# Probabilities times values in four column tiles of 32 in place of two of 64

### Which function is being tuned?

```python
def attention(x, ctx, heads, mask):            # x: 16 x 256 x 256, ctx: 16 x 77 x 256
    q = split(layernorm(x) @ w_q + b_q, heads) # layer 0: 16 heads of 16; layer 1: 8 heads of 32
    k = split(ctx @ w_k + b_k, heads)
    v = split(ctx @ w_v + b_v, heads)
    p = softmax(q @ k.T + mask)                # 256 x 77 for each head and sequence
    return concat(p @ v)                       # the product that the change touches
x = x + tanh(g0) * (attention(x) @ w_out + b_out)   # layer 1 has no w_out
x = x + tanh(g1) * experts(layernorm(x))            # each row goes to its best of 8 experts
```

### What does the change do?

Each product of one head's probabilities with its values is cut into four column tiles of 32 in place of two of 64. Each tile loads 32 columns of the stationary operand, streams the same values and writes its own 32 partitions of PSUM. Nothing else is changed; the constant had no other use.

```diff
-H64 = P // 2
+CT = P // 4
...
                         for k in range(HG):
                             h = (u % 2) * 8 + g * HG + k if L == 0 else g * HG + k
-                            for t in range(2):
-                                rows = slice(t * H64, (t + 1) * H64)
+                            for t in range(4):
+                                rows = slice(t * CT, (t + 1) * CT)
                                 ins = pe.matmul(ps[rows, 6, h * (d + 1):(h + 1) * (d + 1)], pt_sb[g][:, k, rows],
                                                 vaug[:, h * (d + 1):(h + 1) * (d + 1)], start=True, stop=True)
                     ins.then_inc(A["av_ps", L], 1)
```

### What did one profiled run look like?

One profiled execution on the slowest core, in us unless ns is written; L12 is line 12 of the kernel. 1 busy time (PEld: TensorE's weight loads), 2 busy tenths in 40 slices (PEclk: granted clock), 3 DMA queues, 4 the chain that ended last, 5 costly groups with the idle time before them and its releaser, 6 DMA issues. The chain is left out here.

```text
span 1092.8 us, 27487 instructions
## 1 busy us (share of the span) xinstructions
PE 949.8 (87%) x8376; PEld 807.5 (74%) x8377; DVE 637.3 (58%) x1874; ACT 459.5 (42%) x1088; POOL 311.3 (28%) x523
## 2 busy tenths in 40 slices
PE   4899999999999828999999999868998889819995
PEld 3678777777777627999999999736777777717774
DVE  1667777777777643323322332136999999835562
ACT  1344444444444304444454444323443444306663
POOL 3111222232222222322222222110133333236774
PEclk9999999999999958999999999957999999759998
DMA  6112211232211022111111010021122222032331
GB/s 194 52 53 88 86 61 61 67 110 66 61 61 51 21 73 67 40 35 30 37 36 38 29 33 28 5 74 38 51 70 69 69 69 57 21 102 82 102 99 38
DMA packets 57103, 66.16 MB, mean 61 GB/s; under 512 B 12894, under 2 KB 50903, under 8 KB 57056
## 3 DMA queue, kind: packets, MB, share of 16 engines
q1 hardware_dynamic: 48176, 46.77, 15.1%
q0 software_dynamic: 6816, 16.86, 4.3%
q10 hardware_dynamic: 2064, 1.98, 0.6%
HBM read 45.69 MB, written 21.72 MB: 62 GB/s over the span
## 5 line engine op out<-in xcount | busy, mean ns | idle before, releaser
L950 PEld LDWEIGHTS ps<-scratch 128*128 128x128 f32 x1560 | 186.6, 195 | 17.4 <-issue 8.3
L950 PE MATMUL ps<-scratch 128*128 128x128 f32 x1560 | 193.6, 280 | 3.9 <-ACT scratch L664 2.7
L961 PE MATMUL ps<-w2sb,scratch 128*128 x780 | 184.7, 383 | 0.5 <-ACT scratch L672 0.5
L961 PEld LDWEIGHTS ps<-w2sb,scratch 128*128 128x128 f32 x780 | 141.8, 190 | 22.7 <-issue 2.0
L672 ACT ACTIVATE scratch<-ps,b1T 128x128 f32<-128x128 f32 x390 | 109.4, 379 | 115.2 <-PE ps L961 115.2
L756 PE MATMUL ps<-scratch 128*128 128x308 f32 x384 | 125.0, 450 | 22.9 <-DVE scratch L1037 20.9
L421 POOL TENSOR_TENSOR scratch<-scratch,eps 128x1 f32<-128x1 f32 (+1 forms) x142 | 26.6, 187 | 414.3 <-DVE scratch L1017 148.0
L1321 DVE TENSOR_SCALAR scratch<-scratch 128x256 f32<-128x256 f32 x78 | 32.3, 414 | 151.8 <-PE ps L936 136.9
L781 PEld LDWEIGHTS ps<-scratch 77*64 77x64 f32 x3072 | 98.9, 139 | 27.0 <-issue 22.5
L553 ACT ACTIVATE scratch<-ps 77x512 f32<-77x512 f32 x192 | 103.3, 588 | 35.9 <-PE ps L765 34.7
L781 PE MATMUL ps<-scratch 77*64 77x17 f32 (+1 forms) x3072 | 108.8, 217 | 2.0 <-DVE scratch L1079 1.1
(11 more groups left out here) (141 smaller groups left out, 1304.7 us busy)
## 6 DMA issues: line engine op xcount, KB each, us to landing
scratch<-slot_rows SPq DMA_DIRECT2D x78, 129.0 KB, 2.1
w1sb<-in_L_ffn_w_dram SPq DMA_DIRECT2D x16, 512.0 KB
w2sb<-in_L_ffn_w_dram SPq DMA_DIRECT2D x16, 512.0 KB
xres<-in_x_dram SPq DMA_DIRECT2D x16, 256.0 KB
xres<-x_between_layers SPq DMA_DIRECT2D x16, 256.0 KB
scratch<-in_ctx_dram SPq DMA_DIRECT2D x32, 77.0 KB
w1sb<-in_L_ffn_W_dram SPq DMA_DIRECT2D x16, 128.0 KB, 2.2
w2sb<-in_L_ffn_W_dram SPq DMA_DIRECT2D x16, 128.0 KB, 2.1
```

The source lines that it names most:

```text
L950: ins = pe.matmul(ps[:, 2 * r + n // 4, (n % 4) * P:(n % 4 + 1) * P], w1_tile[:, k, n * P:(n + 1) * P], f_xT[:, k, :], start=(k == 0), sto ...
L961: ins = pe.matmul(ps[:, 6, 0:D], f_hT[:, k, :], flat(w2sb[:, bass.ds(e * KC + k, 1), :]), start=False, stop=(k == KC - 1))
```

### What were the times without the change?

| what | value |
|---|---|
| median of 3 runs | 1091.91 us (1090.69 to 1094.23) |
| profiled execution | 1094.92 us, its span 1092.8 us |
| mean granted TensorE clock | 0.941 of full speed |
| TensorE matmul busy | 949.8 us (87%), 8376 instructions |
| TensorE weight load busy | 807.5 us (74%), 8377 instructions |
| VectorE busy | 637.3 us (58%) |
| ScalarE busy | 459.5 us (42%) |
| GpSimd busy | 311.3 us (28%) |
| L781 matmuls, all | 108.8 us busy, x3072, mean 217 ns |
| L781 weight loads, all | 98.9 us busy, x3072, mean 139 ns |

### Did it help?

The kernel now needs 1.1% less time.

With four tiles of 32 the kernel takes 1079.33 us (median of 4 runs, 1075.78 to 1082.38) against 1091.3 us beside it (median of 4). The ratio is 0.9887 with a 95% interval of 0.9847 to 0.9927: about 12 us or 1.1% faster. The forecast was 1069 us, so the direction was right and the gain about half of what was forecast. Counted with a threshold of 2%, which the gain stays under, the outcome is "same", to which the prediction gave 0.11, and not "faster", to which it gave 0.78.

The account below looks back on a forecast made before the run. The prediction took TensorE as the fullest engine in both attention stages; of 38 us saved there about 60% would arrive, 17 us in layer 0 plus 6 in layer 1, 23 in all, from about 1092 to 1069 us, range 1053 to 1092.

Parts of the forecast that it names:

- Tiles at once: Attention products on TensorE: both column tiles work at once, a pair of tiles repeating every 56 ns.
- Size of the saving: Attention products: 30 to 34 ns for four tiles together, 0.4 us less a unit, 38 us of TensorE over 96 units.
- A fixed cost of a round: Attention products: 56 ns is fixed per round whatever the width, time stays near 1092 us; outcome same given 0.11.
- a limit of issue: Attention products: issue at 28 ns limits small instructions, 0.9 us more a unit, about 1160 us; outcome slower given 0.11.
- Share of the saving that arrives: Attention stages: 65% of TensorE's saving reaches the end in layer 0 (17 us), 50% in layer 1 (6 us).

### Why the gain came, and why it was half of the forecast

**Main cause.** The four column tiles of 32 load and multiply side by side, and so a unit's products occupy TensorE for 0.74 us in place of 1.11. That saves 37 us of TensorE time. Only the products of units 0 and 1 of each batch of layer 0 lie on the path: they come ahead of the key projection, whose end lets VectorE start on the masked keys that the next scores need. With four tiles for these two units alone, layer 0 up to the end of batch 14 takes 308.1 us, as in the changed kernel (308.2) and 9.3 us less than before (317.5); with four tiles for units 2 and 3 alone it takes 317.5 us. Layer 1 adds 1.2 us, from its last two products: its steady pace, nine residuals in 63.2 to 63.5 us, is the same with four alternating tiles, with two, with four in a row on one tile and with one piece of 128. The median fell from 1091.3 to 1079.33 us.

**Tiles at once: right.** The prediction read from the 20 ns stretches before, in which two loads start together and the next two some 50 ns later, that column tiles work at once. When the loops were swapped so that four products in a row used the same tile, with the very same instructions, loads came every 20.4 ns in place of 8.4, a unit took 1.50 us, and the kernel 1100.07 us. The gain is in the alternation.

The Trainium skill, TensorE: Matmul & The Clock Gate, in its part on packing small matmuls, says that tiles run concurrently with starts about 4 ns apart. The trace agrees that they overlap; its spacing is 8.4 ns for a load and multiply pair of 32 columns.

**Size of the saving: right.** The forecast was 30 to 34 ns for a round of four tiles and 0.4 us a unit, 38 us in all. Measured were 34 ns, 0.37 us and 37 us of TensorE busy time (949.8 to 912.6).

**A fixed cost of a round, and a limit of issue: not met.** The first rival said that 56 ns belonged to a round and not to its width; the round fell to 34 ns. The Trainium skill, TensorEngine Tiling, Instruction Overhead, puts about 60 cycles on a matmul however few columns it moves; at 2.4 GHz, the level granted in layer 0, that is an estimate of 25 ns. The measured spacings are shorter, 20.4 ns on one tile and 8.4 ns over four, and the measurement decides. (These count the trace's records, of which each product has two; counted by products they are 41 and 17 ns, and the second is still below.) The second rival, a stream limited to one pair in 28 ns by its issue, would have made the kernel about 1160 us; the pairs came every 8.4 ns.

**Share of the saving that arrives: wrong in both layers, and this is the step that failed.** The prediction let 65% of the saving arrive in layer 0 and 50% in layer 1, with no working for either share beyond that TensorE was the fullest engine and that it waits at times, and came to 17 and 6 us. It should have been about 10 and 1. That the time still fell inside its range owes something to a range that reached up to the time before.

- In layer 0 TensorE was busy 147.30 of 160 us, and I took a full engine for a bounding one. A layer of one fixed order has a path that alternates: TensorE from the routing transposes to the key projection, VectorE for the masked keys, and so on. What a faster product gives depends on where it stands. Those of units 2 and 3 stand between the TensorE step that VectorE starts from (the key projection for the one, the scores for the other) and TensorE's wait for VectorE, and the wait took what they saved (0.70 to 1.07 us behind unit 3, for 0.37 us saved). The trace before had shown both waits: up to the end of batch 14, 11.4 us in front of the scores and 9.5 us in front of the routing transposes, 14 waits each. The prediction named waits for VectorE in general, but didn't ask which product ends in front of which wait.
- The share does not follow how full TensorE is: with a unit's products at 0.74, 1.11, 1.50 and 1.86 us, layer 0 up to the end of batch 14 took 308.2, 317.5, 328.6 and 334.1 us with TensorE busy 88, 93, 96 and 98% of it, and each step was 43 to 49% of the change in TensorE's busy time.
- In layer 1 I read VectorE from a window of 680 to 870 us: 129.12 of 190 us, 68%. That window begins with the end of layer 0's experts and the start of layer 1: in its first 75 us VectorE was busy 24.7 us, in the other 115 us 104.4. In the steady part VectorE was as full as TensorE, 91% against 92%. The kernel before, 755 to 900 us:

```profile
755.00:900.00 145.00, 133.01 (x1409) 108.33 (x1405) 131.61 (x393) 59.99 (x117) 41.77 (x69) 1.00 0.23 66
```

TensorE stood still for 12 us there, of which 8.5 us were waits for VectorE, while VectorE waited 1.4 us for TensorE. The kernel after, with the window moved by 13 us:

```profile
742.00:887.00 145.00, 126.39 (x2114) 100.62 (x2105) 131.74 (x392) 59.96 (x116) 41.95 (x69) 1.00 0.23 66
```

TensorE gave up 6.6 us in this stretch and VectorE's share didn't move, 131.61 and 131.74 us: the layer didn't run faster. As in layer 0 the saving went into waits, here mostly for ScalarE. TensorE's waits in the same two stretches, before and then after:

```profile
PE ps L756 <- DVE scratch L1037: 7.2, 11, 0.8
PE ps L725 <- ACT scratch L532: 3.5, 8, 0.5
PE ps L709 <- DVE scratch L1024: 1.3, 3, 0.4
```

```profile
PE ps L756 <- DVE scratch L1037: 7.8, 11, 1.0
PE ps L725 <- ACT scratch L532: 3.7, 8, 0.5
PE ps L737 <- ACT scratch L538: 3.2, 11, 0.3
PE ps L825 <- ACT scratch L569: 2.1, 9, 0.2
PE ps L709 <- DVE scratch L1024: 1.6, 3, 0.5
```

They grew by 6.4 us for the 6.6 us saved. With the mask addition left out in layer 1, which took 24 us from VectorE, the layer shortened by 11 us (201.6 to 190.3), but its pace was again the same with two and with four tiles (nine residuals in 58.96 and 58.97 us). Over the whole layer the four tiles came out 4.4 us ahead, of which 3.2 us fall where the run with two tiles had a granted clock near 0.5 and the other 1.00.

**What isn't settled.** Of the 14.3 us by which the profiled span is shorter, 1.8 us arise before the first changed product runs, and come and go between runs. Of the 10.7 us that units 0 and 1 save up to the end of batch 14 (29 units of 0.37 us), 9.3 us arrive; 1.1 us of the rest stand in the wait in front of the scores (12.5 us in place of 11.4). In the batch read there, VectorE went straight from a routing step to the masked keys, 1.28 us after TensorE began the projection of the values, where it had started after 1.17 us: the masked keys have begun to wait for VectorE itself. In layer 1 it stays open whether VectorE's load or the length of the chain through it sets the pace, and why the granted clock fell in one run and not in the other.

### What carries over to other kernels?

Before pricing a cheaper step of a fixed order, find the next wait behind it on its own engine, and then the step from which the awaited work starts. If the cheaper step lies between the two, its saving goes into the wait, however full the engine is; if it lies ahead of both, the saving can pass through. Read a stage's busy shares from a window of its steady part alone. Before a difference between two traces is put down to the change, compare their pace step by step and the granted clock beside it. Where products are narrow, cut the stationary operand into column tiles and let neighbouring instructions change tiles; with four tiles that did not alternate this kernel was slower than with two that did (1100 against 1089 us).

### What did the runs show of the hardware?

A load and multiply pair of 32 columns came every 20.4 ns when it stayed on one tile of TensorE and every 8.4 ns over four tiles in turn; of 64 columns over two tiles every 28 ns, and of 128 columns every 0.11 us, all at a granted clock of 1.00. Four tiles are thus 2.4 times as fast as one of the same width, not 4 times. What limits the pair at 8.4 ns was not tried. At a granted clock of 0.50 in place of 1.00 eight transposes took 1.91 us in place of 1.04 (the last product of layer 1 with four tiles 1.42 in place of 0.77).
